# Steady batches of a mixer and expert kernel: ScalarE's rows at other banks, turns one or two banks later, row additions and store at the border moved

## What was changed

ScalarE: the two halves of t's rows stand at banks 19 and 21 (both at 19 before), u's split at 23 (20 and 21 before), x's rows at 23, 25 and 27 with both splits at 27, the hidden parts at 28 and 31, the router's sigmoids at 30, both copies of h at 34, and the last rows at 44, 45 (four of them) and 47 instead of 43 to 46. TensorE: turns and products of the expert one or two banks later. VectorE: some weighings stand behind the multiplication or the scan of the plane after, and the last addition stands at the end of a batch. GpSimd: the power for y ahead of the third addition of planes. SyncE: the store of the batch before waits until the current batch's planes are turned. The edits in the last batch only put lines into named functions.

```diff
@@ -426,6 +426,7 @@
                 load_expert(pv)
                 move_x(nx)
                 load_weights(bt, nx)
+                sp.wait_ge(plane_turned, len(TURNED) * (bt.n + 1))
                 store(pv)
 
             def last(bt, pv):
@@ -504,9 +505,9 @@
                 power("x", x_root_in, x_root, nx)
                 add_plane(bt, 0)
                 add_plane(bt, 1)
+                power("y", y_root_in, y_root, pv)
                 add_plane(bt, 2)
                 add_plane(bt, 3)
-                power("y", y_root_in, y_root, pv)
                 add_plane(bt, 4)
 
             def last(bt, pv):
@@ -622,6 +623,7 @@
                 act.activation(up_in1[0:H, chunk(c)], h32[0:H, chunk(c)], ACT.Relu).then_inc(hh_ready, 1)
 
             def copy_high_h(pv, c):
+                act.wait_ge(h_ready, done(pv, c))
                 act.activation(up_in2[0:H, chunk(c)], h32[0:H, chunk(c)], ACT.Relu).then_inc(hh_copied, 1)
 
             def high_h(pv, c):
@@ -664,6 +666,16 @@
                 for t in ts:
                     act.activation(rows[:, t], ps_tok[:, t], ACT.Identity, bias=shift["y"][:, t:t + 1],
                                    scale=root["y"][:, t:t + 1]).then_inc(y_normed, 1)
+
+            def scale_normed_rows(pv, nx, ts):
+                act.wait_ge(xh_moved, 16 * nx.n)
+                act.wait_ge(xl_moved, 16 * nx.n)
+                act.wait_ge(y_scaled, pv.n + 1)
+                scale_rows(pv, ts, normed)
+
+            def scale_previous_rows(pv, ts):
+                act.wait_ge(y_scaled, pv.n + 1)
+                scale_rows(pv, ts, late_rows)
 
             def normalise_first_t(bt):
                 act.wait_ge(t_scaled, done(bt, 0))
@@ -706,38 +718,35 @@
                 for i, bank in enumerate(banks(bt)):
                     if i == 19:
                         normalise_t(pv, tiles(0))
+                    if i == 21:
                         normalise_t(pv, tiles(1))
-                    if i == 20:
+                    if i == 23:
                         high_u(pv, 0)
-                    if i == 21:
                         high_u(pv, 1)
-                    if i == 23:
-                        normalise_x(nx, tiles(0))
+                        normalise_x(nx, (0, 1))
+                    if i == 25:
+                        normalise_x(nx, (2, 3))
+                    if i == 27:
+                        normalise_x(nx, (4, 5, 6, 7))
+                        high_rows_x(nx, 0)
+                        high_rows_x(nx, 1)
+                    if i == 28:
+                        hidden_part(pv, 0)
+                    if i == 30:
                         router_sigmoids(pv)
-                    if i == 27:
-                        normalise_x(nx, tiles(1))
-                        high_rows_x(nx, 0)
-                    if i == 28:
-                        high_rows_x(nx, 1)
-                        hidden_part(pv, 0)
-                    if i == 29:
+                    if i == 31:
                         hidden_part(pv, 1)
-                    if i == 31:
+                    if i == 34:
                         high_h(pv, 0)
-                    if i == 33:
                         high_h(pv, 1)
-                    if i == 43:
+                    if i == 44:
+                        scale_normed_rows(pv, nx, (0, 1))
+                    if i == 45:
                         shares(nx)
-                        act.wait_ge(xh_moved, 16 * nx.n)
-                        act.wait_ge(xl_moved, 16 * nx.n)
-                        act.wait_ge(y_scaled, pv.n + 1)
-                        scale_rows(pv, (0, 1), normed)
-                    if i == 44:
-                        scale_rows(pv, (2, 3), normed)
-                    if i == 45:
-                        scale_rows(pv, (4, 5), normed)
-                    if i == 46:
-                        scale_rows(pv, (6, 7), normed)
+                        scale_normed_rows(pv, nx, (2, 3))
+                        scale_normed_rows(pv, nx, (4, 5))
+                    if i == 47:
+                        scale_normed_rows(pv, nx, (6, 7))
                     evacuate(bt, i, bank, False)
 
             def last(bt, pv):
@@ -759,14 +768,13 @@
                     if i == 28:
                         high_h(pv, 1)
                     if i == 38:
-                        act.wait_ge(y_scaled, pv.n + 1)
-                        scale_rows(pv, (0, 1), late_rows)
+                        scale_previous_rows(pv, (0, 1))
                     if i == 39:
-                        scale_rows(pv, (2, 3), late_rows)
+                        scale_previous_rows(pv, (2, 3))
                     if i == 40:
-                        scale_rows(pv, (4, 5), late_rows)
+                        scale_previous_rows(pv, (4, 5))
                     if i == 41:
-                        scale_rows(pv, (6, 7), late_rows)
+                        scale_previous_rows(pv, (6, 7))
                     if i == 47:
                         normalise_first_t(bt)
                     evacuate(bt, i, bank, False)
@@ -1181,50 +1189,50 @@
                 weigh(bt, pcs[7])
 
             def run(bt, nx, pv):
+                a_moments(pv)
                 pcs = pieces(bt)
-                a_moments(pv)
                 multiply(bt, pcs[0])
                 scan(bt, pcs[0])
-                weigh(bt, pcs[0])
                 residual(pv)
                 t_moments(pv)
                 x_moments(nx)
                 scale_t(pv)
                 multiply(bt, pcs[1])
+                weigh(bt, pcs[0])
+                scale_x(nx)
                 scan(bt, pcs[1])
                 weigh(bt, pcs[1])
-                scale_x(nx)
                 multiply(bt, pcs[2])
                 scan(bt, pcs[2])
-                weigh(bt, pcs[2])
                 route_logits(pv)
-                low_u(pv)
-                route_pick(pv)
                 multiply(bt, pcs[3])
                 scan(bt, pcs[3])
-                weigh(bt, pcs[3])
+                low_u(pv)
+                weigh(bt, pcs[2])
                 low_rows_x(nx)
                 join_h(pv, 0)
+                weigh(bt, pcs[3])
+                route_pick(pv)
                 join_h(pv, 1)
                 multiply(bt, pcs[4])
                 scan(bt, pcs[4])
-                weigh(bt, pcs[4])
                 low_h(pv)
                 multiply(bt, pcs[5])
+                weigh(bt, pcs[4])
                 scan(bt, pcs[5])
+                y_moments(pv)
                 weigh(bt, pcs[5])
-                y_moments(pv)
                 rank_mixers(nx)
                 scale_y(pv)
+                multiply(bt, pcs[6])
                 weights_of(nx)
-                multiply(bt, pcs[6])
                 scan(bt, pcs[6])
+                copy_weights(nx, False)
                 weigh(bt, pcs[6])
-                finish(pv)
-                copy_weights(nx, False)
                 multiply(bt, pcs[7])
                 scan(bt, pcs[7])
                 weigh(bt, pcs[7])
+                finish(pv)
 
             def last(bt, pv):
                 pcs = pieces(bt)
@@ -1399,6 +1407,10 @@
                         pe.wait_ge(y_normed, T * pv.n + 1)
                     turn_plane(pv, p, c)
 
+            def turn_first_planes(bt):
+                pe.wait_ge(y_normed, T * (B - 2) + T // C + 1)
+                turn_planes(bt, TURNED, 0)
+
             def turn_u(pv, c=None):
                 if c == 0:
                     pe.wait_ge(u_first_ready, 1)
@@ -1524,19 +1536,19 @@
 
             def run(bt, nx, pv):
                 for i, bank in enumerate(banks(bt)):
-                    if i == 5:
+                    if i == 6:
                         turn_planes(pv, (5, 6, 7))
-                    if i == 22:
+                    if i == 24:
                         turn_u(pv)
-                    if i == 23:
+                    if i == 25:
                         route(pv)
-                    if i == 28:
+                    if i == 30:
                         down(pv)
-                    if i == 38:
+                    if i == 39:
                         up(pv)
-                    if i == 39:
+                    if i == 40:
                         gates(nx)
-                    if i == 45:
+                    if i == 47:
                         turn_weights(nx)
                     product(bt, i, bank, False)
 
@@ -1553,8 +1565,7 @@
                     if i == 33:
                         up(pv)
                     if i == 40:
-                        pe.wait_ge(y_normed, T * (B - 2) + T // C + 1)
-                        turn_planes(bt, TURNED, 0)
+                        turn_first_planes(bt)
                     product(bt, i, bank, False)
                 turn_u(bt, 0)
                 route_half(bt, 0)
```

## What the kernel has to compute

```python
xn = _layernorm(x)
g, v, d = (einsum('bsd,mde->mbse', xn, W) + b for W, b in ((Wg, bg), (Wv, bv), (Wd, bd)))
h = _linear_scan(sigmoid(g) * tanh(v), 0.001 + 0.998 * sigmoid(d))    # along the tokens
x = x + _layernorm(einsum('bsm,mbsd->bsd', comb, h))                  # comb: softmax of the top 2 of 4
z = layernorm(_layernorm(x)) * ln_g + ln_b
idx = argmax(softmax(bn(mean(z, tokens)) @ Wr + br))                  # one expert for a batch
y = (relu(z @ W_down[idx] + b_down[idx]) @ W_up[idx] + b_up[idx]) * gate
x = x + _layernorm(y)
```

## Baseline

| | before |
|---|---|
| time, median of 3 runs | 664.01 us (662.39 to 665.97) |
| span of the profiled execution | 660.2 us |
| PE busy | 607.5 us (92%) |
| DVE busy | 585.2 us (89%) |
| ACT busy | 459.5 us (70%) |
| POOL busy | 105.3 us (16%) |
| start of the turns of planes in two batches that follow each other | 244.34 and 318.56 us |

### Profiler output for the unedited kernel

One profiled execution on the slowest core, in us unless ns is written; L12 is line 12 of the kernel. 1 busy time (PEld: TensorE's weight loads), 2 busy tenths in 40 slices (PEclk: granted clock), 3 DMA queues, 4 the chain that ended last, 5 costly groups with the idle time before them and its releaser, 6 DMA issues. The chain is left out here.

```text
span 660.2 us, 9326 instructions
## 1 busy us (share of the span) xinstructions
PE 607.5 (92%) x3254; PEld 307.8 (47%) x3254; DVE 585.2 (89%) x1094; ACT 459.5 (70%) x791; POOL 105.3 (16%) x109
## 2 busy tenths in 40 slices
PE   2999999899999999899999999899999999999572
PEld 1554454445544554445544554445544544544431
DVE  6699989998899979998899979998899988879866
ACT  2748656997579676997579676997579666777304
POOL 2002112212120202212120202212110202112011
PEclk9989999999999999999999999999999999999798
DMA  8751856153833737153833737144823836221003
GB/s 226 160 192 33 180 101 231 40 104 62 254 98 68 137 90 262 35 105 66 242 111 70 135 105 248 36 84 85 280 72 66 137 79 210 44 49 34 0 14 126
DMA packets 75771, 77.08 MB, mean 117 GB/s; under 512 B 36262, under 2 KB 66250, under 8 KB 75722
## 3 DMA queue, kind: packets, MB, share of 16 engines
q1 hardware_dynamic: 69676, 56.30, 29.9%
q0 software_dynamic: 6048, 20.19, 16.4%
HBM read 38.85 MB, written 8.52 MB: 72 GB/s over the span
## 5 line engine op out<-in xcount | busy, mean ns | idle before, releaser
L1377 PE MATMUL ps_main<-xh,w_hi 128*128 128x512 f16 x768 | 292.5, 381 | 4.4 <-issue 2.9
L1377 PE MATMUL ps_main<-xl,w_hi 128*128 128x512 f16 x768 | 292.3, 381 | 0.0
L1377 PE MATMUL ps_main<-xh,w_lo 128*128 128x512 f16 x768 | 292.3, 381 | 0.0
L916 DVE TENSOR_TENSOR_SCAN hid<-decay_s,hid 128x1024 f32<-128x1024 f32 (+1 forms) x64 | 138.2, 2159 | 6.6
L583 ACT ACTIVATE hid<-ps_main,vecs 128x512 f32<-128x512 f32 x128 | 88.7, 693 | 74.3 <-PE ps_main L1377 74.1
L1377 PEld LDWEIGHTS ps_main<-xh,w_hi 128*128 128x128 f16 x768 | 76.0, 99 | 96.0 <-ACT gate_s L583 4.3
L1377 PEld LDWEIGHTS ps_main<-xl,w_hi 128*128 128x128 f16 x768 | 75.4, 98 | 91.4 <-issue 1.5
L583 ACT ACTIVATE gate_s<-ps_main,vecs 128x512 f32<-128x512 f32 x128 | 88.5, 692 | 39.4 <-PE ps_main L1377 38.7
L583 ACT ACTIVATE decay_s<-ps_main,vecs 128x512 f32<-128x512 f32 x128 | 88.6, 693 | 38.4 <-PE ps_main L1377 36.9
L1377 PEld LDWEIGHTS ps_main<-xh,w_lo 128*128 128x128 f16 x768 | 75.4, 98 | 83.6 <-issue 1.1
L485 POOL DMA_DIRECT2D hid<-hid x42 | 37.3, 914 | 282.3 <-DVE hid L928 170.5
(11 more groups left out here) (152 smaller groups left out, 593.5 us busy)
## 6 DMA issues: line engine op xcount, KB each, us to landing
hid<-hid POOLq DMA_DIRECT2D x35, 512.0 KB, 4.6
comb_all<-comb_dram SPq DMA_DIRECT2D x32, 512.0 KB, 5.9
x_in<-in_L_attn_x SPq DMA_DIRECT2D x16, 512.0 KB, 9.9
resid<-in_L_attn_x SPq DMA_DIRECT2D x8, 1024.0 KB, 5.9
out<-resid SPq DMA_DIRECT2D x7, 1024.0 KB, 9.6
hid<-hid POOLq DMA_DIRECT2D x7, 256.0 KB, 3.3
expert<-experts SPq DMA_DIRECT2D x8, 192.5 KB, 3.8
w_stage<-in_L_attn_Wg SPq DMA_DIRECT2D x4, 256.0 KB, 3.8
```

The costliest lines, as they stand in the source:

```text
L916: dve.tensor_tensor_scan(states(pc), staged(decay_s, pc, pc.c), states(pc), start, ALU.mult, ALU.add).then_inc(scanned, 1)
L1377: ins = pe.matmul(ps_main[:, i % BANKS], w[:, 3 * m + kind, k, half * P:(half + 1) * P], v[:, bt.par, span(c), k], start=(n == 0), stop=(n ...
```

## A guess before measuring

TensorE was taken as the limit in six steady batches, its short waits for ScalarE setting the pace. Stalls of 2.7 us less 0.7 and 0.3 us made 1.7 us a batch, 10 us in all: 674 us, between 656 and 684 us.

## Timing with the edit

Run time went up by 1.1%.

| | before | after |
|---|---|---|
| time, median | 664.73 us (662.39 to 665.97, 4 runs) | 670.83 us (669.91 to 673.28, 4 runs) |
| ratio to before | | 1.0114, 95% interval 1.0081 to 1.0147 |
| span of the profiled execution | 660.2 us | 671.5 us |
| mean granted clock of PE | 0.985 | 0.976 |
| DVE busy | 585.2 us | 581.0 us |

The account below looks back on a forecast made before the run.

Parts of the forecast that it names:

- slower as the likeliest case: Whole kernel: slower by over 0.5% given 0.65, within 0.5% 0.13, faster by over 0.5% 0.22.
- The gain: Waits for normalised rows and split of u, in steady batches: 0.7 us a batch taken back by moving turns later.
- rows of t would come 0.6 us late and the route wait 0.4 us: Second half of rows, behind banks 19 and 20, ends 0.6 us after TensorE asks; route still waits about 0.4 us.
- the 1.9 us that the prediction held possible: Most that later turns can recover a batch: 7.7 us for rows plus 3.5 us for u, over six batches.
- ScalarE's work ahead of bank 27: After bank 26 is read: decay copy 1.08, four x rows 2.06, two splits 1.05, eviction 0.69; about 5.6 us.
- the stall: TensorE at bank 30's product, needing bank 27 read: about 1.5 us, after 3.2 us of work and 0.9 us lead.
- The three banks of the prediction: PSUM was said to have three banks, so the product of bank 30 needs bank 27 read.
- four rows ahead of bank 45: At the border, behind bank 44's copy and two rows: another 1.2 us, more where row weights come late.
- a batch was to be 1.7 us longer: Steady batch: 2.7 us of stalls less 0.7 us gain, less 0.3 us; times six is 10 us.
- 0.3 us for VectorE's smaller waits: Steady batch: some 0.3 us taken off the 2.0 us lengthening for smaller waits of VectorE.
- The way to the other side: ScalarE reaches banks 27 and 45 with enough lead, so the 11.2 us come back: 653 us; faster given 0.22.
- both blocks: ScalarE's work ahead of evictions at banks 27 and 45, forecast to cost 1.5 us and 1.2 us a batch.

## Review

### Why the prediction was near in time and wrong in cause

The prediction was 674 us, between 656 and 684 us, and slower as the likeliest case; 670.83 us was measured. The main cause is one that it did not contain. **The change moved VectorE's copy of the mixer weights ahead of the weighing of plane 6, so that three loads of 512 KB can now start together with the last DMA that adds planes (the fourth follows 5 us later). At the three borders of six where they meet, that addition lands after 8.7 to 10.2 us, against 5.2 to 5.6 us at the three others and 4.6 to 4.9 us in the kernel before, and TensorE waits for it at the turns of planes.**

In the profiled execution this is 11.7 us of waits at three borders. The turns behind each wait, in part or all, and 4 to 6 matmuls after them ran at the lower clock as well (granted 0.50 and 0.51 at the border of 321 us, matmuls 0.43 us apart and not 0.22). From these three borders to the next group of turns it took 4.1, 6.1 and 5.3 us longer than in the changed kernel with the loads held until the addition had landed, about 15.5 us. In the medians the difference is 11 us, 670.83 against 659.65 us. With the copy's line alone put back, the changed kernel took 659.49 us (0.995 of before). With that line alone moved in the kernel before, it took 686.16 us (1.036).

Point by point:

- *The gain was to be 0.7 us a batch, as rows of t would come 0.6 us late and the route wait 0.4 us.* This was too small by more than half. The gain is all of the 1.9 us that the prediction held possible: the gap in the products at the turns of u fell from 3.12 to 1.74 us, with no wait left there, at the route from 1.62 to about 1.26 us, and 0.21 us at bank 33 went, together 1.9 us a batch.
- *ScalarE's work ahead of bank 27 was to be 5.6 us with a decay copy in it, and the stall 1.5 us.* This is the step of the reasoning that failed first. The decay copy runs once a plane, behind every sixth bank (23, 29, 35, ...). The prediction had one ahead of bank 27 and one behind bank 44, and there is none at either place. In the trace before, the copy starts at 277.73 us, behind bank 23, and the rows of x follow the read of bank 26 at once (281.04 us). So ScalarE's work ahead of bank 27 was put 1 us too high. (The three banks of the prediction are those that this kernel gives to products.) ScalarE's timeline after:

```profile
281.11 0.71 ACT L584 ACTIVATE hid<-ps_main,vecs 128x512 f32<-128x512 f32 x1
281.68 2.10 ACT L644 ACTIVATE x_in<-x_in,shift_x,root_x 128x256 f32<-128x256 f32 x4
283.65 2.03 ACT L662 ACTIVATE normed<-x_in 128x1024 f16<-128x1024 f32 x2
285.54 0.71 ACT L584 ACTIVATE gate_s<-ps_main,vecs 128x512 f32<-128x512 f32 x1
```

  From bank 26 read (281.82) to bank 27 read (286.25) there are 4.4 us. TensorE has down in that time, and down now waits for VectorE's low part of u, which the change put behind the scan of plane 3:

```profile
285.01 1.89 PE L1462 MATMUL ps_aux<-u_split,expert 128*128 128x512 f16 x8 [0.74 <-DVE u_split L969]
286.74 0.38 PE L1385 MATMUL ps_main<-xh,w_hi 128*128 128x512 f16 x1
```

  Bank 27 is read 0.5 us before the product of bank 30 starts, so the block costs nothing in this kernel. Had down not waited its 0.74 us, that product would have been due at 286.00 us, 0.25 us ahead of the read: that is an estimate of what the block would cost by itself, against 1.5 us forecast. The cost at this place is 0.8 us a batch (the gap went from 1.80 to 2.62 us), and the trace puts it down to VectorE's low part of u; no run moved that part alone.
- *At the border, four rows ahead of bank 45 were to cost 1.2 us.* The mechanism is right and the size was too large: the product of the next batch's bank 0 waits for that eviction of ScalarE (L584), 0.55 us longer than usual at five of the six borders, and 0.83 us at one.
- *So a batch was to be 1.7 us longer.* Where the loads and the addition do not meet, it is 0.2 to 0.6 us shorter (74.0 to 73.6 us against 74.2 us): 1.9 us gained, 0.8 and 0.55 or 0.83 us lost. The sum also took off 0.3 us for VectorE's smaller waits; in the trace before TensorE waited for VectorE once in six batches, 1.1 us, and after the change it waits 0.7 us in each. The sum had the wrong sign. What made the kernel slower is the term that was missing.
- *The way to the other side, with both blocks hidden, was 653 us.* The two kernels in which loads and addition are apart took 659.49 and 659.65 us: the gain was there, and the two new small waits, for VectorE ahead of down and for ScalarE at the border, took most of it back.

That the time lay in the range, and the slowdown itself, were therefore luck. The forecast was 10 us of loss from blocks ahead of evictions. Without the meeting of loads and addition the kernel is about 4 us faster than before (0.994 to 0.995), and that meeting, which the prediction did not have, adds 11 us. The diff showed the cause. The line of the copy changed places with the weighing, and who is released by each (the save with its loads, and the last addition) can be read in the code.

The Trainium skill, DMA: Bandwidth & Descriptors, section Issuing engines are not separate DMA queues, says that transfers started by the sync or the gpsimd engine end on the same 16 DMA engines and interleave. The traces agree in part. The addition, on GpSimd's queue, went from 4.6 us to as much as 10.9 us beside loads on SyncE's, and near 321 us packets of both moved in the same stretch. But in the 4.8 us ahead of that stretch only the loads' packets moved, as the section on the hardware shows.

### What to carry to other kernels

When an engine's instruction moves past another, ask for both which DMAs they release and when their data are due; an instruction that only copies 32 rows can start 1.5 MB of loads at once. If TensorE waits for a transfer at a fixed place and bulk loads have slack, let the queue that issues them wait until the transfer has landed: here that was as fast as the later copy (659.65 us against 659.49 us). A wait that appears at three of seven like borders points to a race between two transfers, and the table of issue times and landings for each border finds it sooner than totals do. Count periodic work such as a copy once a plane by its condition in the code before it enters a sum.

### What the runs showed of the hardware

- In these runs the transfer whose packets began first went ahead, and less than 1 us of issue time decided which one that was. Loads issued between 0.28 us ahead of the addition and 0.28 us behind it gave landings of 7.3 to 10.9 us; loads issued 1.04 to 1.8 us behind it gave 5.1 to 5.7 us. No run had a distance between 0.3 and 1.04 us. The packets of the two queues (q0 is GpSimd's with the addition, q1 is SyncE's with the loads) show the order. Where the loads came 1.04 us or more behind, the addition's packets began 1.4 us after its issue, and those of the loads only 4.2 to 4.6 us after it, when the addition's were nearly all under way. Where they were issued together, the loads' packets began first, and the addition's came 4.0 to 5.5 us after its issue (2.1 and 2.3 us at two borders, which landed after 7.7 and 7.3 us). The first fence is the kernel with the copy put back, from the addition's issue at 310.76 us to 315.10 us; the 0.02 MB on q1 are mostly the save. The other two are the changed kernel from 315.40 to 320.20 us, and from there to 325.60 us. The columns are packets, MB and their time as a share of the 16 DMA engines.

```profile
q0 software_dynamic: 123, 0.50, 73.0%
q1 hardware_dynamic: 48, 0.02, 1.5%
```

```profile
q1 hardware_dynamic: 186, 0.70, 77.4%
```

```profile
q1 hardware_dynamic: 318, 1.17, 55.2%
q0 software_dynamic: 144, 0.52, 48.9%
```

  Why the second transfer's packets are held back so long stays open.
- A stall of TensorE at a border costs more than its length. At 321 us TensorE did only eight turns in 4.3 us. The 16 turns behind took 3.4 us and not 1.7 us, and then the granted clock stood at 0.51 for 2.3 us, with matmuls 0.43 us apart. In the kernel before with the copy moved, the border at 327 us had a like wait (3.81 against 3.30 us). There the 16 turns took 3.1 us, and the clock was back when the products began. The columns are those of the stretches above:

```profile
326.90:334.90 8.00, 4.18 (x27) 3.91 (x25) 0.78 (x1) 0.69 (x1) 0.00 (x0) 0.79 1.04 337
334.90:337.00 2.10, 2.10 (x12) 0.96 (x10) 1.91 (x6) 0.61 (x2) 0.00 (x0) 1.00 1.08 361
```

- The save of 16 KB of mixer weights took between 1.7 and 3.4 us from its issue to the first load behind it in the changed kernel. As the addition always came 1.71 us behind the save, this scatter alone made fast and slow borders within one execution.
